# Where the cross attention's mask is added: a TensorE product or a VectorE addition

## The diff under test

VectorE adds the mask while it moves the scores from PSUM into `prob`; TensorE's second product is gone. The maximum is then taken from SBUF, and the exponential works in place in SBUF. The scores' PSUM bank is released by the addition and no longer by the exponential. The wait for the transposes of two elements back moves from ScalarE to the addition. In VectorE's order, the sum of group 0 now stands ahead of the maximum of group 1, and the additions are put in between. The mask is one float32 copy of 77 columns in place of six bfloat16 ones.

```diff
@@ keys_block
-            for i in range(max(HEADS)):
-                dve.tensor_scalar(m.xmask[:, i, :], m.mask8[:, :], MASKED, None, ALU.mult).then_inc(s.bf, 1)
-            dve.wait_ge(s.bf, 3 + max(HEADS))
+            dve.tensor_scalar(m.xmask[:, :], m.mask8[:, :], MASKED, None, ALU.mult).then_inc(s.bf, 1)
+            dve.wait_ge(s.bf, 4)
@@ wide_attention, tensor
             def scores(t, g):
-                wait(pe, s.ex, 3 * (t - 1) + g + 1)
-                pe.matmul(SC(g), xnT[:, t % 2, :], keys[:, t // GB % 2, t % GB, own(g), :], start=True, stop=False)
-                pe.matmul(SC(g), m.ident16[:, :], m.xmask[:, 0:HEADS[g], :], start=False, stop=True).then_inc(s.sc, 1)
+                wait(pe, s.msk, 3 * (t - 1) + g + 1)
+                pe.matmul(SC(g), xnT[:, t % 2, :], keys[:, t // GB % 2, t % GB, own(g), :], start=True, stop=True).then_inc(s.sc, 1)
@@ vector
+            def mask(t, g):
+                wait(dve, s.sc, 3 * t + g + 1)
+                wait(dve, s.pt, 3 * (t - 1))
+                dve.tensor_tensor(heads(t, g), SC(g), m.xmask[:, :].unsqueeze(1).broadcast_to([128, HEADS[g], C2]),
+                                  ALU.add).then_inc(s.msk, 1)
+
             def top(t, g):
-                wait(dve, s.sc, 3 * t + g + 1)
+                wait(dve, s.msk, 3 * t + g + 1)
                 wait(dve, s.ex, 3 * (t - 2) + g + 1)
-                dve.tensor_reduce(mx[:, t % 2, own(g)], SC(g), AX.X, ALU.max, negate=True).then_inc(s.mx, 1)
+                dve.tensor_reduce(mx[:, t % 2, own(g)], heads(t, g), AX.X, ALU.max, negate=True).then_inc(s.mx, 1)
...
                 if t < B:
+                    mask(t, 0)
                     top(t, 0)
+                    mask(t, 1)
+                    total(t, 0)
                     top(t, 1)
-                    total(t, 0)
                 if more_k:
                     keep_keys(dve, nk)
                 if t < B:
+                    mask(t, 2)
                     total(t, 1)
                     top(t, 2)
@@ scalar
             def expo(t, g):
                 wait(act, s.mx, 3 * t + g + 1)
-                wait(act, s.pt, 3 * (t - 1))
                 for j in range(HEADS[g]):
                     h = FIRST[g] + j
-                    ins = act.activation(prob[:, t % 2, C2 * h:C2 * h + C2], SC(g)[:, j, :], ACT.Exp, bias=mx[:, t % 2, h:h + 1])
+                    own_head = prob[:, t % 2, C2 * h:C2 * h + C2]
+                    ins = act.activation(own_head, own_head, ACT.Exp, bias=mx[:, t % 2, h:h + 1])
                 ins.then_inc(s.ex, 1)
@@ decoder_program
-                m.causal, m.xmask = sf("causal", [128, HG, 128], BF16), sf("xmask", [128, max(HEADS), C2], BF16)
+                m.causal, m.xmask = sf("causal", [128, HG, 128], BF16), sf("xmask", [128, C2])
```

More of the change, by code:

```diff
@@ L927, in wide_attention @@
 def wide_attention(nc, ctx, m, d):
-    s = Sems(nc, ctx, "wide", "xn xt xtc key_made key_kept key_kept_act value_made value_kept sc mx ex sum rec nrm pt ptc y res zero")
+    s = Sems(nc, ctx, "wide", "xn xt xtc key_made key_kept key_kept_act value_made value_kept sc msk mx ex sum rec nrm pt ptc y res zero")
     stored = [ctx.enter_context(nc.semaphore(f"wide_stored{i}")) for i in range(2)]
```

## What the kernel has to compute

```python
scores = jnp.einsum('bhqd,bhkd->bhqk', q, k) / jnp.sqrt(jnp.float32(HD))
scores = jnp.where(mask[None, None, :, :], jnp.float32(NEG), scores)
attn = jax.nn.softmax(scores, axis=-1)
ctx = jnp.einsum('bhqk,bhkd->bhqd', attn, v)
ctx = ctx.transpose(0, 2, 1, 3).reshape(xq.shape[0], xq.shape[1], H * HD)
return jnp.einsum('bsf,fd->bsd', ctx, W_o)
```

## Where the time went without the edit

| what | before |
|---|---|
| median of three (lowest to highest) | 758.26 us (757.73 to 759.22) |
| the profiled execution: its time, its span | 756.29 us, 754.5 us |
| PE busy | 650.3 us (86%) |
| DVE busy | 467.7 us (62%) |
| ACT busy | 443.1 us (59%) |
| POOL busy | 212.8 us (28%) |
| mask product, L1028 | 48 times, 327 ns for 385 columns, 358 ns for 462 |
| scores product, L1027 | 96 records (two for each product), 487 to 627 ns |
| maximum from PSUM, L1108 | 48 times, mean 576 ns |
| exponential of one head, L1173 | 256 times, mean 349 ns |

### Profiler output for the unedited kernel

One profiled execution on the slowest core, in us unless ns is written; L12 is line 12 of the kernel. 1 busy time (PEld: TensorE's weight loads), 2 busy tenths in 40 slices (PEclk: granted clock), 3 DMA queues, 4 the chain that ended last, 5 costly groups with the idle time before them and its releaser, 6 DMA issues. The chain is left out here.

```text
span 754.5 us, 14234 instructions
## 1 busy us (share of the span) xinstructions
PE 650.3 (86%) x4387; PEld 467.8 (62%) x4402; DVE 467.7 (62%) x1246; ACT 443.1 (59%) x1465; POOL 212.8 (28%) x374
## 2 busy tenths in 40 slices
PE   2888888868989999999747489999579989999988
PEld 1566656647446666676535368888356756677688
DVE  4778878765146656665698788888758860212232
ACT  1677877855455666567535289999447756342410
POOL 2344444410012221222221547777012220000000
PEclk9999999987999999999959789999779999999999
DMA  7200000000236575553200000000020000100102
GB/s 214 67 1 2 2 1 1 3 2 1 55 71 147 135 159 118 134 124 75 62 1 0 0 2 3 2 1 3 2 83 1 1 1 15 56 29 28 42 0 57
DMA packets 56241, 32.08 MB, mean 43 GB/s; under 512 B 2290, under 2 KB 54507, under 8 KB 56171
## 3 DMA queue, kind: packets, MB, share of 16 engines
q1 hardware_dynamic: 55451, 30.69, 16.2%
q10 hardware_dynamic: 720, 0.52, 0.2%
HBM read 20.07 MB, written 11.14 MB: 41 GB/s over the span
## 5 line engine op out<-in xcount | busy, mean ns | idle before, releaser
L848 ACT ACTIVATE self_prob<-self_pS,self_mx 128x128 f32<-128x128 f32 x256 | 73.4, 380 | 33.5 <-DVE self_mx L742 33.5
L1163 POOL TENSOR_TENSOR wide_prob<-wide_prob,wide_rec 128x385 f32<-128x385 f32 (+1 forms) x48 | 41.9, 873 | 134.3 <-DVE wide_rec L1115 134.3
L1620 DVE TENSOR_TENSOR eo<-ex_pE,b 64x512 f32 (+1 forms) x32 | 22.0, 688 | 90.3 <-PE ex_pE L1587 90.1
L1602 ACT ACTIVATE ex_hT<-ex_pH,ex_b 128x512 f32<-128x512 f32 x64 | 41.5, 687 | 54.8 <-DVE ex_b L1613 41.4
L1173 ACT ACTIVATE wide_prob<-wide_pS,wide_mx 128x77 f32<-128x77 f32 x256 | 61.1, 349 | 18.9 <-DVE wide_mx L1108 18.6
L577 ACT ACTIVATE cross_prob<-cross_pS,cross_mx 128x77 f32<-128x77 f32 x256 | 63.6, 362 | 10.6 <-DVE cross_mx L489 10.6
L742 DVE TENSOR_REDUCE self_mx<-self_pS 128x4 f32<-128x512 f32 x64 | 43.8, 685 | 29.4 <-PE self_pS L670 14.7
L1587 PEld LDWEIGHTS ex_pE<-w,ex_hT 128*128 128x128 f32 x512 | 58.3, 192 | 3.3 <-issue 3.3
L1587 PE MATMUL ex_pE<-w,ex_hT 128*128 128x128 f32 x512 | 58.3, 275 | 0.0
L1576 PE MATMUL ex_pH<-slotsT,w 128*128 (+1 forms) x128 | 56.2, 593 | 1.6 <-PEq L1395 1.6
L424 PE MATMUL cross_pS<-cross_kmask,cross_qk 128*128 128x308 f32 x128 | 48.3, 460 | 5.9 <-ACT cross_prob L577 5.9
(11 more groups left out here) (252 smaller groups left out, 1599.8 us busy)
## 6 DMA issues: line engine op xcount, KB each, us to landing
wide_mixed<-wide_mixed_hbm SPq DMA_DIRECT2D x16, 576.0 KB, 4.3
wide_mixed_hbm<-wide_made SPq DMA_DIRECT2D x10, 512.0 KB
w<-in_L_ffn_w_dram SPq DMA_DIRECT2D x16, 256.0 KB, 2.9
wide_mixed_hbm<-wide_made SPq DMA_DIRECT2D x6, 384.0 KB
x<-in_x_dram SPq DMA_DIRECT2D x4, 256.0 KB, 4.5
out_dram<-cb_res SPq DMA_DIRECT2D x4, 256.0 KB, 2.3
wide_mixed_hbm<-wide_made SPq DMA_DIRECT2D x6, 128.0 KB
wide_mixed_hbm<-wide_made SPq DMA_DIRECT2D x7, 104.0 KB
```

Source lines behind the costliest of these rows:

```text
L848: ins = act.activation(prob[:, v % NG, i, :], SC(v)[:, i, :], ACT.Exp, bias=mx[:, v % 2, i:i + 1])
```

## On the chip

Change in run time: +4.4%.

The changed kernel took 792.23 us in the median (791.05 to 792.90), the kernel before, measured beside it, 758.74 us: ratio 1.0444, 95% interval 1.0428 to 1.0461, so 33.5 us slower. The profiled execution of it has a span of 791.1 us against 754.5 us.

What follows compares the result with a forecast made beforehand. It took TensorE as the limit through element 11, then the VectorE-ScalarE ping-pong. Terms +6.5, +3, -2.5 and +0.5 us made +7.5 us, taken as +6.5 us after 1 us absorbed: 764.8 us, range 757 to 771 us.

Steps and rivals of the forecast that it cites:

- The additions' own length: Wide attention, VectorE: three added mask additions take about 0.55 us for 385 columns, 0.63 us for 462, 1.7 us per element.
- The chain: Wide attention, each element: mask, maximum, exponentials, sum, next maximum run serially, some 8.5 us from first mask to last sum.
- TensorE has no gap, so the product's 0.51 us is the gain: Wide attention to element 11: removing three mask products saves 0.51 us per element if TensorE stays the limit.
- Seven elements with three value products keep part of the gain, -2.5 us: Wide attention, seven elements of about 11.4 us: they keep part of the removed products' gain, -2.5 us together.
- The exponentials' length: Wide attention, ScalarE in each element's chain: the three groups' exponentials take 1.40, 1.23 and 1.18 us.
- The first: Wide attention, first element: it adds about 0.5 us.
- The four with two value products: Wide attention, four elements with keys, about 10.0 us: they become chain-bound near 10.9 us, +3 us together.
- The last four: Wide attention, last four elements, without keys, 7.2 to 8.0 us apart: each grows 1.4 to 1.9 us, +6.5 us together.
- a microsecond for waits that would absorb it: Stage before the wide attention: its small waits could absorb 1 us, so +7.5 us was taken as +6.5 us.

## Looking back

### Why the prediction was right in direction and wrong in size

It forecast 764.8 us (757 to 771), 6.5 us slower. The kernel took 792.2 us, 33.5 us slower. An element below is one of the 16 batch elements that the wide attention takes in turn, counted from 0; its length is the distance between the first VectorE instructions of two successive elements. In elements 0 to 11 TensorE also makes key products ("with keys"); the 16 heads of an element go through the softmax in groups 0, 1 and 2.

**The main cause.** The change loses because it puts three additions of VectorE into the softmax of an element, makes the softmax one serial chain of VectorE and ScalarE, and makes ScalarE's exponentials in it longer, while the product it removes was worth little. The stage grew from 162.65 to 197.25 us. By runs of kernels with single parts of the change, each compared with the one above it:

| part | per element at full clock (element 8) | in the stage |
|---|---|---|
| product gone, nothing in its place | 10.92 to 10.71 us | -2.9 us |
| additions on VectorE in its place | 10.71 to 11.40 us | +10.9 us |
| exponentials read SBUF, not PSUM | 11.40 to 11.92 us | +8.4 us |
| sum of group 0 ahead of maximum of group 1 | 11.92 to 12.55 us | +10.2 us (16 times 0.64) |
| TensorE's clock falls in some elements | not at full clock | +8.0 us (the rest) |
| sum | +1.63 us | +34.6 us |

With the last two parts of the change undone, the order and the SBUF source, the kernel took 766.5 us; without the additions too, and with no mask at all, it took 754.9 us.

**The additions' own length: right.** The estimate from neighbouring rows was 0.55 us for 385 columns and 0.63 us for 462; they took 0.56 and 0.64 us.

**The chain: right as a mechanism.** The prediction said that mask, maximum, exponentials, sum and next maximum would follow one another. The timeline of after shows them so. From first mask to last sum it forecast 8.5 us, and element 6 took 8.91 us. Moving the one line back, so that the maximum of group 1 again goes ahead of the sum of group 0, shortened element 8 by 0.63 us and the kernel by 19.3 us.

**"TensorE has no gap, so the product's 0.51 us is the gain": wrong.** TensorE was recorded as busy for 20.00 of 20 us, but with the three products left out an element with keys fell by 0.2 to 0.3 us only, and the kernel by 3.0 us in all (754.9 against 757.9 us). Busy time with modelled ends was taken for a throughput limit. With the order alone changed, in the kernel before, an element with keys grew by 0.5 to 0.6 us: there was hardly any slack under TensorE, and the elements were already closed by a loop through VectorE, ScalarE and TensorE. What the loop held of the product is argued from sizes and not shown: 0.2 us is about the one product of 462 columns (0.19 us) between an element's first scores and its first maximum, and putting the product back into the changed kernel lengthened an element by 0.18 us too. The 0.33 us of elements with two value products is more than that and stays open.

**"Seven elements with three value products keep part of the gain, -2.5 us": the step that failed most.** They grew by 16.2 us together: 1.6 us each at full clock, 3.1 to 3.3 us in the three where the clock fell. That alone is 18.7 us of the miss. The prediction gave them 11.4 us before, which two of them had; the other five had 10.9 us. It followed VectorE's chain but left out what TensorE waits for in that order. In the changed kernel, element 2 (from 241.53), two waits followed each other (timeline):

```profile
248.91 0.79 PE L969 MATMUL wide_pK<-ck,score_w 128*128 128x308 f32 x2 [1.16 <-DVE wide_keys L986]
249.77 0.57 ACT L1000 ACTIVATE wide_made<-wide_pV 128x512 f32<-128x512 f32 x1
...
250.40 1.13 PE L979 MATMUL wide_pV<-value_w,ck 128*128 128x512 f32 x2 [0.70 <-ACT wide_made L1000]
```

In the kernel before, element 2 (from 233.23), the same two products show no wait:

```profile
239.69 0.79 PE L970 MATMUL wide_pK<-ck,score_w 128*128 128x308 f32 x2
...
240.31 1.08 PE L980 MATMUL wide_pV<-value_w,ck 128*128 128x512 f32 x2
```

The third value product needs ScalarE's eviction of the second, and that stands behind the exponentials of the last group. It began 7.08 us into the element before and 8.87 us into it after. So the later end of those exponentials delays TensorE, and TensorE's later last key product delays the next element. An element with three value products pays the lengthening in full, like one with two.

**The exponentials' length: a term that was mis-sized.** The prediction took 1.40, 1.23 and 1.18 us from rows in which they read PSUM. The change makes them read SBUF: 1.61, 1.36 and 1.36 us, 0.5 us more in the element and 8.4 us in the stage. Letting VectorE add the mask in place in PSUM, so that the exponentials read PSUM again, took 0.51 us off the element. The Trainium skill, page "VectorE: DVE Perf Modes", section "The TRN2 errata", lists ScalarE's fixed cost as 224 cycles from SBUF and 172 from PSUM at 1.2 GHz; worked out from it, an estimate, that is 43 ns for one exponential and 0.69 us for the 16 of an element. The traces agree in kind: 0.54 us in the exponentials, 0.51 us in the element.

**The other elements.** The first was to grow by 0.5 us and grew by 3.3 us. The four with two value products were to grow by 3 us together and grew by 6.0 us. The last four were to grow by 6.5 us and grew by 9.1 us (33.8 to 43.0 us from the first maximum or mask of element 12 to the last residual). With the 16.2 us of the seven that is the 34.6 us. The prediction also took off a microsecond for waits that would absorb it; with every group of elements above its forecast, the runs show no such saving.

**The clock was not thought of.** Before, all elements ran at a granted clock of 1.00. After, elements 0, 1, 3 and 4 had a mean of 0.88, and the last two 0.83 and 0.87. The stretches around one fall, in element 1, and the same stretch of element 2, where the clock stayed:

```profile
234.10:236.20 2.10, 0.80 (x3) 0.31 (x3) 1.06 (x3) 1.83 (x6) 0.65 (x1) 1.00 0.32 77
236.20:239.56 3.36, 3.36 (x11) 2.33 (x11) 1.22 (x4) 0.60 (x1) 0.83 (x1) 0.54 1.14 308
...
248.00:250.10 2.10, 0.79 (x2) 0.30 (x2) 1.06 (x4) 1.59 (x6) 0.83 (x1) 1.00 0.97 238
250.10:254.08 3.98, 3.68 (x19) 2.55 (x20) 2.50 (x8) 1.33 (x3) 0.83 (x1) 1.00 0.35 90
```

In element 1 TensorE was busy for 0.80 of 2.10 us, and then had 3.36 us of work at near the lower level of 1.2 GHz, on the path: VectorE stood for 2.97 us before the last key eviction of that element. Taking work off TensorE does not bring the falls by itself: with the products left out, and in each kernel in which the order or the exponentials' source was put back, the early elements all ran at 1.00. They fell only where the new order and the SBUF source stood together, which makes TensorE's waits the longest; the last two elements fell also with the new order and the PSUM source. With TensorE's product put back into the changed kernel, of the early elements only the first had 0.88, although each was 0.18 us longer at full clock. The Trainium skill, page "TensorE: Matmul & The Clock Gate", Part 1, says that activity releases the throttle, and in the early elements this run agrees. Its last element was at 0.76, below the 0.87 of the changed kernel, and the two kernels' times do not differ beyond their intervals. What tips one element and not the next is open. The 8 us are a remainder in one profiled execution, but the four timed runs of the changed kernel lie within 1.9 us of one another and all have a mean granted clock of 0.933, and the four with the product put back have 0.942 to 0.946.

### What to carry to other kernels

An engine shown as busy all the time may still only be one station of a loop: leave its work out in one run before you pay for its removal elsewhere. When an operation gets another source, take its length from rows with that source; with 16 short exponentials per element, 34 ns each became 8 us. Read that length from a row's total and not from the mean of its overlapping records: the mean stayed at 349 and 347 ns. On an in-order engine that feeds another one, issue what the other waits for (the next maximum) ahead of what nobody is hurried by (the last sum): one line was worth 10 us of chain, and 18 to 19 us with the clock.

### What the runs showed of the hardware

Five ScalarE exponentials over 77 columns took 1.19 us from PSUM (with VectorE's mask added there) and 1.36 us in place in SBUF, six 1.41 and 1.61 us. VectorE's maximum hardly cared: 0.54 to 0.56 us from PSUM before, 0.53 us from SBUF after, for 385 columns.

The granted clock of TensorE can fall where a chain on other engines makes it wait: after a stretch in which it was busy for 0.80 of 2.10 us, the granted clock of the next 3.36 us was 0.54. The same stretch in the next element, 0.79 of 2.10 us, brought no fall. The changed kernel had four early elements of 14.1 to 14.6 us at 0.88; the others with three value products took 12.55 to 13.07 us at 1.00. The same kernel with 0.51 us more TensorE work per element had one, and its stage was 2.0 us shorter, in one profiled execution of each.
